# Attention over key chunks on eight cores: scores by pairs of heads, values behind the scores, the last sum in halves

## The chip, the cores and the metric

One Trainium2 chip, all 8 of its cores, each with its own share of the queries. The metric is device time in microseconds of the slowest core. Engines: TensorE (PE), VectorE (DVE), ScalarE (ACT), GpSimd (POOL), SyncE (SP).

## What is computed

```
xn  = layernorm(x)                                   # x: 4 batches x 1024 tokens x 128
q   = xn @ Wq.T            (8 heads of 32)
lat = xn @ Wkv_down.T      (64)
k, v = lat @ Wk_up.T, lat @ Wv_up.T
attn = softmax(q k' / sqrt(32)) v ;  attention = attn @ Wo.T
gates = two largest of softmax(xn @ router_w + router_b) over 9 experts (the ninth is xn itself)
ffn  = sum_e gate_e * gelu(xn @ w1_e) @ w2_e  +  gate_8 * xn
out  = x + attention + ffn
```

## The kernel before

Each core has 512 queries (W) of one batch and all 1024 keys of that batch. A first part (to about 88 us) normalizes and transposes x, makes q, k and v, runs the eight experts, and takes each query's largest score per head. It lays q and k out as stacked tiles `qst` and `kst` whose last row subtracts that maximum inside the score product.

The attention loop then has 16 steps, i = 0 to 15: two groups g of four heads (HG), and for each the eight chunks c of 128 keys (KC); i = 8 g + c. In a step

- PE makes the scores of four heads, keys on partitions and 512 queries along the free dimension, one matmul and one PSUM bank a head (`scores`, L760 to L776). The table ST cuts the four heads into parts: before, heads 0 and 1 in banks 0 and 1, head 2 in bank 4, head 3 in bank 5. Part p of step i waits until the exponential of the same part of step i-1 has read its banks (L768);
- ACT takes exponentials of each part into one of five tiles P (L410 to L414), one instruction a part;
- PE multiplies P by v (`values`, L790; two passes for each of four heads, side by side in columns), two steps behind;
- DVE adds the four heads' P up over the chunks into `sums` (`add_up`, L602). A sum waits for all parts of its step. The first chunk of a group needs no sum of its own, and the last chunk of group 1 is left out (LAST_SUMMED), so 13 sums are made, 7 in group 0 and 6 in group 1.

PE sums over the partitions with a product by ones (`denominators`, L801). DVE inverts the sums through two transposes for each half of the queries (`invert`, L570) and scales the values into `on`; PE projects (`project`, L815); DVE adds to the result and two transfers write it. For group 0 this stands inside the loop (denominators in step 10, inversion on DVE behind the second sum of group 1, projection in step 13), for group 1 behind it. The order on each engine is the order of the code; nothing is rescheduled.

In L818 to L834 PE's order in a step is part 0, part 1, the values of step i-2, part 2. The first scores (step 0) stand among the last experts, by FIRST_SCORES.

Of the kernel before, what the change touches and what calls it, by code (L numbers as in the profile page):

```python
# [9 lines left out]
W = B * T // CORES  # L10
TT = T // 128
OT = W // 128
G = 2
HG = H // G
KC = T // 128
FC = F // 128
S = E * FC
# [3 lines left out]
PB = 5  # L21
# [7 lines left out]
ALU = mybir.AluOpType  # L29
# [6 lines left out]
AUX = 4  # L36
PAIR = {("q",): 4, ("k", 0): 6, ("k", 1): 4, ("v", 0): 6, ("v", 1): 4}
WKV_BANK = 7
ST = ((0, (0, 1)), (4, (2,)), (5, (3,)))
NS = len(ST)  # L40
PS_O = (2, 6)
PS_D = ((3, 3), (3, 0))
# [20 lines left out]
    AT_STEP.setdefault(at, []).append(u)  # L63
AT_STEP[22] = [("turn", 0)]
TURN_1_AT = 1
FIRST_SCORES = {S + 1: (0,), S + 3: (1, 2)}
GATE_CHUNK = 2
ROUTE = {2: "probabilities", 3: "first", 4: "second"}

# [6 lines left out]
def build(nc, x_d, xT_d, w_d, kvw_d, const_d, out_d):  # L76
    gates_d = nc.dram_tensor("gates_d", (E1 * OT, 128), fp32, kind="Internal").ap()
    ctx = ExitStack()
    with ctx:
        def sb(name, shape, dt=fp32, at=ctx):  # L80
            return at.enter_context(nc.sbuf_tensor(name, shape, dt))

        def sem(name):
            return ctx.enter_context(nc.semaphore(name))
# [57 lines left out]
        P = [sb(f"P{i}", [128, HG, W]) for i in range(PB)]  # L142
        sums = sb("sums", [128, G, HG, W])
# [30 lines left out]
        st_ready, exp_done, pv_done = sem("st_ready"), sem("exp_done"), sem("pv_done")  # L174
        dve_sums, den_done = sem("dve_sums"), sem("den_done")
# [8 lines left out]
        LAST_SUMMED = (KC - 1, KC - 2)  # L184
        DENS = ((1, 1), (3, 5))

        def sums_upto(i):

            g, c = divmod(i, KC)
            return LAST_SUMMED[0] * g + max(c, 1)  # L190

        def split3(out, w_hi, w_lo, m_hi, m_lo, start=True, stop=True):

# [7 lines left out]
        HALF = (slice(0, W // 2), slice(W // 2, W))  # L201
# [107 lines left out]
        def _(act):  # L309
# [93 lines left out]
            for i in range(G * KC):  # L403
                if i < PB:

                    act.wait_ge(down_done, min(2 * i + 2, E) if i < 4 else E)
                if i >= PB:
                    act.wait_ge(pv_done, i - PB + 1)
                    act.wait_ge(dve_sums, sums_upto(i - PB))
                for j, (bank, heads) in enumerate(ST):  # L410
                    act.wait_ge(st_ready, NS * i + j + 1)
                    n = len(heads)
                    nc.scalar.activation(P[i % PB][:, heads[0]:heads[0] + n, :], psum[:, bank:bank + n, :], ACT.Exp,  # L413
                                         scale=SCALE).then_inc(exp_done, 1)  # L414
# [4 lines left out]
        def _(dve):  # L419
# [134 lines left out]
            for s in range(S + FC):  # L554
                e, c = divmod(s, FC)
# [46 lines left out]
            def add_up(i):  # L602
                g, c = divmod(i, KC)
                dve.wait_ge(exp_done, NS * (i + 1))
                if c > 1:
                    dve.wait_ge(dve_sums, sums_upto(i - 1))
                nc.vector.tensor_tensor(sums[:, g], (P[(i - 1) % PB] if c == 1 else sums[:, g])[:, :, :],  # L607
                                        P[i % PB][:, :, :], ALU.add).then_inc(dve_sums, 1)

            for i in range(G * KC):  # L610
                if i == TURN_1_AT:
                    unit("turn", 1)
                g, c = divmod(i - 1, KC)
                if 1 <= c <= LAST_SUMMED[g]:
                    add_up(i - 1)
                if i == KC + 3:
                    invert(0)
# [8 lines left out]
        def _(pe):  # L626
# [45 lines left out]
            def down(s):  # L672
                e, c = divmod(s, FC)
                if c == 0:
                    pe.wait_ge(w2_split, e + 1)
                    if e == 0:
                        pe.wait_ge(xlo_set, 3)
                    elif e == 1:
                        pe.wait_ge(shifted, 1)
                    else:  # L680
                        pe.wait_ge(yg_done, e - 1)
                out, w = psum[:, DOWN[e % 2], :], slice(128 * c, 128 * c + 128)
                if c in SPLIT:
                    pe.wait_ge(hlo_pool if SPLIT[c] == "pool" else hlo_dve, e + 1)
                    last = split3(out, w2_hi[:, e % 2, w], w2_lo[:, e % 2, w], h_hi[:, e % 2, c, :],
                                  h_lo[:, e % 2, c, :], c == 0, c == FC - 1)
                else:
                    pe.wait_ge(gelu_done, s + 1)
                    last = nc.tensor.matmul(out, w_f[:, e, F + 128 * c:F + 128 * c + 128], hf[:, e % 2, c, :],  # L689
                                            start=c == 0, stop=c == FC - 1)  # L690
                if c == FC - 1:
                    last.then_inc(down_done, 1)

            def wait_read(u):
                pe.wait_ge(aux_read, count(u))
# [64 lines left out]
            def scores(i, part):  # L760
                g, c = divmod(i, KC)
                bank, heads = ST[part]
                if c == 0 and part == 0:
                    pe.wait_ge(stacked[g], 16 * 6 * HG)
                    pe.wait_ge(ones_in, 16)
                    pe.wait_ge(max_in[g], 16)
                if i:
                    pe.wait_ge(exp_done, NS * (i - 1) + part + 1)  # L768
                elif part == 0:
                    pe.wait_ge(gelu_done, S)  # L770
                elif part == 1:
                    wait_read(LAST_MAX[1])
                for j, h in enumerate(heads):
                    last = nc.tensor.matmul(psum[:, bank + j, :], kst[:, g, h, 128 * c:128 * c + 128],  # L774
                                            qst[:, g, h, :], start=True, stop=True)
                last.then_inc(st_ready, 1)  # L776

            for s in range(S + FC):
# [6 lines left out]
                if s >= FC:  # L785
                    down(s - FC)
                for part in FIRST_SCORES.get(s, ()):
                    scores(0, part)

            def values(i):  # L790
                g, c = divmod(i, KC)
                pe.wait_ge(exp_done, NS * (i + 1))
                if i == 0:
                    pe.wait_ge(yg_done, E - 1)
                for h in range(HG):
                    rows = slice(HD * h, HD * h + HD)
                    last = nc.tensor.matmul(psum[rows, PS_O[g], :], v[:, c, 128 * g + HD * h:128 * g + HD * h + HD],  # L797
                                            P[i % PB][:, h, :], start=c == 0, stop=c == KC - 1, skip_group_check=True)
                last.then_inc(pv_done, 1)

            def denominators(g, c, bank, cols, first, last):  # L801

                if c == LAST_SUMMED[g]:
                    pe.wait_ge(dve_sums, sums_upto(KC * g + c))
                    src = sums[:, g]
                else:
                    pe.wait_ge(exp_done, NS * (KC * g + c + 1))
                    src = P[(KC * g + c) % PB]
                for h in range(HG):
                    rows = slice(HD * h, HD * h + HD)  # L810
                    end = nc.tensor.matmul(psum[rows, bank, cols], ones[:, 0:HD], src[:, h, cols], start=first, stop=last,
                                           skip_group_check=True)
                end.then_inc(den_done, 1)

            def project(g, j):  # L815
                pe.wait_ge(on_done, 2 * g + (2 if g == 0 else j + 1))
                return nc.tensor.matmul(psum[:, PS_OUT[j], HALF[j]], wo[:, D * g:D * g + D], on[:, g, HALF[j]],
                                        start=g == 0, stop=g == 1)  # L818

            for i in range(G * KC):  # L820
                for part in range(NS):

                    if i >= 2 and part == NS - 1:
                        values(i - 2)
                    if i:
                        scores(i, part)
                if i == TURN_1_AT:
                    unit("turn", 1)
                if i == KC + 2:
                    wait_read(("turn", 1))  # L830
                    denominators(0, KC - 1, PS_D[0][0], slice(0, W), True, True)
                if i == KC + 5:
                    project(0, 0)
                    project(0, 1)  # L834
            values(G * KC - 2)
            pe.wait_ge(den_turned, 2)
            pe.wait_ge(exp_done, NS * (G * KC - 1) + 1)
            for j in range(2):
                denominators(1, KC - 1, PS_D[1][j], HALF[j], True, False)
                denominators(1, KC - 2, PS_D[1][j], HALF[j], False, True)  # L840
# [39 lines left out]
```

## Time and profile before

| | us |
|---|---|
| timed runs | 135.81 and 137.26, median 136.53 |
| the profiled execution | 136.21 |
| its span, slowest core | 133.9 (cores 132.2 to 133.9) |
| busy in it: PE / DVE / ACT / POOL | 119.0 / 101.1 / 79.6 / 43.8 |

Times are counted from the start of the span. A busy PE is a row of pipelined matmuls: a matmul's record is longer than the distance to the next one's start, and it is the distance that counts.

### The profile page before, as it was taken

Reading aid. Unit: us, or ns where it says so; the run is one execution under the profiler, and the core shown is the slowest. Engines: PE = TensorE matmul, PEld = TensorE weight load, DVE = VectorE, ACT = ScalarE, POOL = GpSimd, SP = SyncE. Lnnn points to the kernel's source line nnn. Section 1 sums busy time; section 2 is a strip of 40 time slices with the busy share of each in tenths; the row PEclk is TensorE's granted clock in tenths of the full one; section 3 lists DMA queues with packets and bytes.
Section 4 is the critical chain, followed back from the end, with each engine's and each line's share of the span. In section 5 each row is a group of like instructions: output and inputs, shape, how many; then the busy total and the mean of one; then the engine's idle time right before and its main releaser. Section 6 shows DMA issues by size and latency. Waiting matters only on the chain.

```text
span 133.9 us, 1664 instructions; the slowest of 8 cores (132.2 to 133.9 us)
## 1 busy us (share of the span) xinstructions
PE 119.0 (89%) x575; PEld 68.0 (51%) x575; DVE 101.1 (75%) x125; ACT 79.6 (59%) x135; POOL 43.8 (33%) x43
## 2 busy tenths in 40 slices
PE   6995889999889999899789998699999999999571
PEld 6954656886545654555446563353434432453230
DVE  1642917497768969897786969893999989999882
ACT  4234994795381655528345375149999996979100
POOL 2022136062066766885816539315000000000000
PEclk9999555999999999999999999999999999999998
DMA  3999997300079999559800000000000000000002
GB/s 100 166 316 302 376 329 195 85 2 0 6 162 238 343 233 241 142 119 212 198 2 0 0 0 0 0 0 7 0 0 0 0 0 5 0 0 2 0 0 78
DMA packets 5815, 12.92 MB, mean 96 GB/s; under 512 B 1132, under 2 KB 2544, under 8 KB 5680
## 3 DMA queue, kind: packets, MB, share of 16 engines
q1 hardware_dynamic: 5248, 12.29, 33.7%
q10 hardware_dynamic: 560, 0.53, 1.9%
q8 instruction: 4, 0.07, 0.2%
q14 instruction: 3, 0.02, 0.1%
HBM read 7.78 MB, written 0.28 MB: 60 GB/s over the span
## 4 chain that ended last, share of the span: by engine, by line
PE 55%; DVE 24%; DMA 7%; ACT 6%; issue 4%; SPq 1%; DVEq 0%
DVE sums L607 10%; PE psum L194 10%; PE psum L689 9%; DVE halfmax L527 9%; PE psum L195 8%; PE psum L196 8%; PE psum L774 7%; DMA w_f<-w_dram 7%; PE psum L797 6%; PE psum L748 5%; ACT P L413 2%; DVE denT L579 1%; ACT L358 1%; ACT L353 1%; DVE rden L587 1%
## 5 line engine op out<-in xcount | busy, mean ns | idle before, releaser
L527 DVE TENSOR_REDUCE halfmax<-psum 128x4 f32<-128x2048 f32 x16 | 36.7, 2291 | 10.0 <-PE psum L748 10.0
L413 ACT ACTIVATE P<-psum 128x512 f32<-128x512 f32 (+1 forms) x48 | 32.8, 740 | 7.7 <-PE psum L774 6.7
L388 ACT ACTIVATE hf<-psum 128x512 f32<-128x512 f32 x32 | 19.1, 598 | 14.4 <-PE psum L196 14.4
L261 POOL TENSOR_TENSOR w_lo<-w_f,w_hi 128x512 fp32r<-128x512 f32 (+1 forms) x16 | 16.1, 1008 | 31.0 <-ACT w_hi L330 25.5
L607 DVE TENSOR_TENSOR sums<-sums,P 128x2048 f32<-128x2048 f32 x11 | 25.2, 2290 | 1.0
L194 PE MATMUL psum<-xhi,w_lo 128*128 128x512 f32 x32 | 19.3, 604 | 2.7 <-POOL w_lo L261 2.2
L774 PE MATMUL psum<-qst,kst 97*128 97x512 f32 x64 | 20.8, 434 | 0.3 <-ACT P L413 0.3
L774 PEld LDWEIGHTS psum<-qst,kst 97*128 97x128 f32 x64 | 11.0, 188 | 15.9 <-ACT P L413 14.2
L797 PE MATMUL psum<-P,v 128*32 128x512 f32 x128 | 17.0, 604 | 0.0
L689 PE MATMUL psum<-hf,w_f 128*128 128x512 f32 x32 | 17.0, 618 | 0.0
L387 ACT ACTIVATE h_hi<-psum 128x512 fp32r<-128x512 f32 x16 | 9.6, 599 | 11.3 <-PE psum L196 11.2
L277 POOL TENSOR_TENSOR acc<-acc,yg 128x512 f32<-128x512 f32 x8 | 12.6, 1571 | 10.3 <-DVE yg L551 9.9
L196 PE MATMUL psum<-xlo,w_hi 128*128 128x512 f32 x32 | 13.6, 425 | 0.0
L195 PE MATMUL psum<-xhi,w_hi 128*128 128x512 f32 x32 | 13.5, 422 | 0.0
L748 PE MATMUL psum<-k_hi,q_hi 32*128 32x512 f32 x64 | 8.1, 495 | 4.5 <-DVE halfmax L527 4.0
L194 PEld LDWEIGHTS psum<-xhi,w_lo 128*128 128x128 f32 x32 | 6.5, 202 | 7.7 <-issue 2.4
L261 POOL TENSOR_TENSOR h_lo<-hf,h_hi 128x512 fp32r<-128x512 f32 x8 | 10.2, 1278 | 0.0
L195 PEld LDWEIGHTS psum<-xhi,w_hi 128*128 128x128 f32 x32 | 6.6, 207 | 3.9 <-issue 3.1
L748 PEld LDWEIGHTS psum<-k_hi,q_hi 32*128 32x128 f32 x64 | 3.1, 181 | 10.7 <-DVE halfmax L527 6.2
L194 PE MATMUL psum<-h_hi,w_lo 128*128 128x512 f32 x16 | 7.6, 474 | 0.0
L196 PEld LDWEIGHTS psum<-xlo,w_hi 128*128 128x128 f32 x32 | 6.6, 205 | 1.7
L632 PE MATMUL psum<-ones 128*128 128x128 f32 x28 | 6.2, 410 | 1.1 <-DVE ones L428 1.1
(119 smaller groups left out, 148.2 us busy)
## 6 DMA issues: line engine op xcount, KB each, us to landing
w_f<-w_dram SPq DMA_DIRECT2D x8, 512.0 KB, 10.0
kst<-k_hi SPq DMA_DIRECT2D x16, 128.0 KB, 6.1
qst<-q_hi SPq DMA_DIRECT2D x16, 64.0 KB, 3.0
gbc<-gates_d SPq DMA_DIRECT2D x1, 1024.0 KB, 12.0
kst<-k_lo SPq DMA_DIRECT2D x8, 128.0 KB, 6.2
gbc<-gates_d SPq DMA_DIRECT2D x1, 768.0 KB, 8.9
qst<-q_lo SPq DMA_DIRECT2D x8, 64.0 KB, 2.8
gbc<-gates_d SPq DMA_DIRECT2D x1, 512.0 KB, 6.1
```

The source lines that it names most:

```text
L194: nc.tensor.matmul(out, w_lo, m_hi, start=start, stop=False)
L195: nc.tensor.matmul(out, w_hi, m_hi, start=False, stop=False)
L196: return nc.tensor.matmul(out, w_hi, m_lo, start=False, stop=stop)
L261: return nc.gpsimd.tensor_tensor(out, whole, high.bitcast(fp32), ALU.subtract)
L388: nc.scalar.activation(hf[:, e % 2, c, :], src, ACT.Gelu).then_inc(gelu_done, 1)
L413: nc.scalar.activation(P[i % PB][:, heads[0]:heads[0] + n, :], psum[:, bank:bank + n, :], ACT.Exp, scale=SCALE).then_inc(exp_done, 1)
L527: nc.vector.reduce_max(halfmax[:, g, kh, :, qt], psum[:, AUX:AUX + HG, :], AX.X).then_inc(aux_read, 1)
L607: nc.vector.tensor_tensor(sums[:, g], (P[(i - 1) % PB] if c == 1 else sums[:, g])[:, :, :], P[i % PB][:, :, :], ALU.add).then_inc(dve_sums, 1)
L689: last = nc.tensor.matmul(out, w_f[:, e, F + 128 * c:F + 128 * c + 128], hf[:, e % 2, c, :], start=c == 0, stop=c == FC - 1)
L748: last = nc.tensor.matmul(psum[:, AUX + h, :], q_hi[rows, g, 128 * qt:128 * qt + 128], k_hi[rows, g, W * kh:W * kh + W], start=True, stop= ...
L774: last = nc.tensor.matmul(psum[:, bank + j, :], kst[:, g, h, 128 * c:128 * c + 128], qst[:, g, h, :], start=True, stop=True)
L797: last = nc.tensor.matmul(psum[rows, PS_O[g], :], v[:, c, 128 * g + HD * h:128 * g + HD * h + HD], P[i % PB][:, h, :], start=c == 0, stop= ...
```

## The change

The table of parts has two entries, each with two heads and two banks (part 1: heads 2 and 3, banks 4 and 5), so an exponential is always 1024 wide and there are two a step, not three. In the loop PE makes both parts first and the values of step i-2 behind them. The denominators of group 0 and the projection, which stand at the end of a step, now lie between blocks of values and of scores. The last sum (step 14) is two instructions, one for each half of the queries, and each half's denominators wait for their half alone. One wait ahead of the last denominators is gone.

```diff
-ST = ((0, (0, 1)), (4, (2,)), (5, (3,)))
+ST = ((0, (0, 1)), (4, (2, 3)))
...
-FIRST_SCORES = {S + 1: (0,), S + 3: (1, 2)}
+FIRST_SCORES = {S + 1: (0,), S + 3: (1,)}
...
-        def sums_upto(i):
+
+        def sums_upto(i, half=0):
...
-            return LAST_SUMMED[0] * g + max(c, 1)
+            return LAST_SUMMED[0] * g + max(c, 1) + half
...
-                nc.vector.tensor_tensor(sums[:, g], (P[(i - 1) % PB] if c == 1 else sums[:, g])[:, :, :],
-                                        P[i % PB][:, :, :], ALU.add).then_inc(dve_sums, 1)
+                before = P[(i - 1) % PB] if c == 1 else sums[:, g]
+                for cols in HALF if (g, c) == (G - 1, LAST_SUMMED[G - 1]) else (slice(0, W),):
+                    nc.vector.tensor_tensor(sums[:, g, :, cols], before[:, :, cols], P[i % PB][:, :, cols],
+                                            ALU.add).then_inc(dve_sums, 1)
...
-                    pe.wait_ge(dve_sums, sums_upto(KC * g + c))
+                    pe.wait_ge(dve_sums, sums_upto(KC * g + c, cols.start // (W // 2)))
...
-                for part in range(NS):
-
-                    if i >= 2 and part == NS - 1:
-                        values(i - 2)
-                    if i:
+                if i:
+                    for part in range(NS):
                         scores(i, part)
+                if i >= 2:
+                    values(i - 2)
...
-            pe.wait_ge(exp_done, NS * (G * KC - 1) + 1)
```

On PE, around steps 10 and 11, before. L774 are score products, L797 values, L811 denominators, and the single score product is head 3 of step 10:

```order
L797 MATMUL psum<-P,v 32x512 x4
L774 MATMUL psum<-qst,kst 128x512
L811 MATMUL psum<-sums,ones 32x512 x4
L774 MATMUL psum<-qst,kst 128x512 x3
L797 MATMUL psum<-P,v 32x512 x4
```

The same place of the changed kernel (L777 scores, L800 values, L814 denominators):

```order
L777 MATMUL psum<-qst,kst 128x512 x4
L800 MATMUL psum<-P,v 32x512 x4
L814 MATMUL psum<-sums,ones 32x512 x4
L777 MATMUL psum<-qst,kst 128x512 x4
L800 MATMUL psum<-P,v 32x512 x4
```

Head 3's product stood behind the values of its step and now stands ahead of them; the denominators follow the values at once.

On ACT, the exponentials of the steps that write P0 and P1, with what they wait for, before:

```order
L413 ACTIVATE P0<-psum 128x1024 [waits st_ready,dve_sums,pv_done]
L413 ACTIVATE P0<-psum 128x512 [waits st_ready] x2
L413 ACTIVATE P1<-psum 128x1024 [waits st_ready,dve_sums,pv_done]
L413 ACTIVATE P1<-psum 128x512 [waits st_ready] x2
```

and in the changed kernel:

```order
L414 ACTIVATE P0<-psum 128x1024 [waits st_ready,dve_sums,pv_done]
L414 ACTIVATE P0<-psum 128x1024 [waits st_ready]
L414 ACTIVATE P1<-psum 128x1024 [waits st_ready,dve_sums,pv_done]
L414 ACTIVATE P1<-psum 128x1024 [waits st_ready]
```

The two narrow exponentials of a step became one wide one that starts when both products are there.

On DVE, the end of group 1 of the changed kernel, with the waits; before, the two halves were one 128x2048 row with the same waits:

```order
L610 TENSOR_TENSOR sums<-sums,P 128x2048 [waits dve_sums,exp_done] x3
L610 TENSOR_TENSOR sums<-sums,P 128x4x256 [waits dve_sums,exp_done]
L610 TENSOR_TENSOR sums<-sums,P 128x4x256
L580 STREAM_TRANSPOSE denT<-psum 128x256 [waits den_done]
```

The second half waits for nothing, and the transpose behind it needs the first half's denominators alone.

## Rows read from the trace of the kernel before

**Rows 1.** The page, 40 slices of the span: granted clock of PE, in tenths of full speed.
```profile
PEclk9999555999999999999999999999999999999998
```
**Rows 2.** Stretches: length, busy us of PE, PEld, DVE, ACT, POOL; granted clock, DMA share, GB/s.
```profile
13.40:23.40 10.00, 8.78 (x21) 5.91 (x22) 6.21 (x14) 8.28 (x15) 3.83 (x4) 0.50 0.90 301
92.90:109.50 16.60, 16.60 (x96) 6.52 (x94) 15.97 (x7) 16.00 (x24) 0.00 (x0) 1.00 0.01 1
...
124.40:131.60 7.20, 4.45 (x52) 1.81 (x44) 5.75 (x11) 0.16 (x1) 0.00 (x0) 1.00 0.00 0
```
**Rows 3.** The chain that ended last: start, length, engine and line.
```profile
108.71 0.44 PE psum L774
...
109.17 0.61 ACT P L413
...
109.81 2.31 DVE sums L607
```
**Rows 4.** VectorE in order of time: start, length, what; idle before it, by whom.
```profile
92.83 2.29 DVE L607 TENSOR_TENSOR sums<-P 128x2048 f32<-128x2048 f32 x1 [0.95 <-ACT P L413]
95.22 14.27 DVE L607 TENSOR_TENSOR sums<-sums,P 128x2048 f32<-128x2048 f32 x6
109.81 2.29 DVE L607 TENSOR_TENSOR sums<-P 128x2048 f32<-128x2048 f32 x1 [0.31 <-ACT P L413]
112.20 2.29 DVE L607 TENSOR_TENSOR sums<-sums,P 128x2048 f32<-128x2048 f32 x1
114.41 0.44 DVE L579 STREAM_TRANSPOSE denT<-psum 128x256 f32<-128x256 f32 x1
...
117.19 9.46 DVE L607 TENSOR_TENSOR sums<-sums,P 128x2048 f32<-128x2048 f32 x4
127.41 0.45 DVE L579 STREAM_TRANSPOSE denT<-psum 128x256 f32<-128x256 f32 x1 [0.76 <-PE psum L811]
...
128.50 0.41 DVE L579 STREAM_TRANSPOSE denT<-psum 128x256 f32<-128x256 f32 x1
```
**Rows 5.** TensorE in order of time, neighbours of one kind merged.
```profile
97.03 1.06 PE L797 MATMUL psum<-P,v 128*32 128x512 f32 x8
98.02 1.21 PE L774 MATMUL psum<-qst,kst 97*128 97x512 f32 x4
...
112.19 0.96 PE L774 MATMUL psum<-qst,kst 97*128 97x512 f32 x3
```
**Rows 6.** TensorE, single score products, from narrow stretches.
```profile
89.61 0.40 PE L774 MATMUL psum<-qst,kst 97*128 97x512 f32 x1
...
91.87 0.50 PE L774 MATMUL psum<-qst,kst 97*128 97x512 f32 x1 [0.30 <-ACT P L413]
92.21 0.40 PE L774 MATMUL psum<-qst,kst 97*128 97x512 f32 x1
...
95.90 0.50 PE L774 MATMUL psum<-qst,kst 97*128 97x512 f32 x1
96.24 0.40 PE L774 MATMUL psum<-qst,kst 97*128 97x512 f32 x1
96.47 0.39 PE L774 MATMUL psum<-qst,kst 97*128 97x512 f32 x1
```
**Rows 7.** ScalarE, single exponentials, from narrow stretches.
```profile
90.78 1.03 ACT L413 ACTIVATE P<-psum 128x1024 f32<-128x1024 f32 x1
92.16 0.63 ACT L413 ACTIVATE P<-psum 128x512 f32<-128x512 f32 x1
...
94.84 1.02 ACT L413 ACTIVATE P<-psum 128x1024 f32<-128x1024 f32 x1
95.76 0.59 ACT L413 ACTIVATE P<-psum 128x512 f32<-128x512 f32 x1
...
113.03 1.02 ACT L413 ACTIVATE P<-psum 128x1024 f32<-128x1024 f32 x1 [1.14 <-PE psum L774]
```
**Rows 8.** VectorE's narrow operations, grouped by line and shape: count, busy us, mean ns.
```profile
L599 DVE TENSOR_TENSOR on<-psum,rden 128x256 f32<-128x256 f32 x4 | 1.4, 396 | 0.0
```

## The prediction

> **What bounds the kernel now.** The time to explain is the profiled execution's own, 136.21 us: a span of 133.9 us and 2.3 us around it. It lies between the two timed runs (135.81 and 137.26, median 136.53). I first read the page's slices: in the attention loop (88 to 126 us) PE's granted clock is 0.9 or more [rows 1]. The busy time by stage has PE full, 16.60 of 16.60 us from 92.9 to 109.5, but also VectorE at 15.97 and ScalarE at 16.00 [rows 2]. Three engines are near full, so shares don't tell which one sets the end. The chain does: before 109.8 it runs through the loop's matmuls, at 109.17 it passes an exponential, and from 109.81 to 126.65 it is VectorE alone [rows 3, 4].
>
> So I read VectorE in order of time [rows 4]. In group 0 it waits for the exponentials of step 1 until 92.83 and then makes seven sums of 2.29 us, one each 2.40 us (95.22 + 14.27 = 109.49 is their end). Group 1's first sum waits for the exponentials of step 9 (0.31 us) and starts at 109.81. Then nothing of PE or ScalarE holds VectorE until its last sum ends, 117.19 + 9.46 = 126.65. Now it waits 0.76 us for PE's sums over partitions and starts the first transpose at 127.41. The rest is a fixed tail: transposes, scaling, projection, output. The end is therefore the start of group 1's first sum, plus VectorE work, plus one wait. An edit to the loop counts only as far as it moves step 9's exponentials; beyond that VectorE's 2.40 us a step hides it.
>
> **The loop in detail.** PE repeats four score products and one block of values every 2.12 us (scores start at 95.90 and at 98.02, with the values at 97.03 between them) [rows 5, 6]. ScalarE starts a 512-wide exponential 0.92 us after a 1024-wide one (94.84, 95.76), 0.10 before the wide one's end [rows 7]; its three records of 1.02 and twice 0.59, less that overlap each, are 1.90 us a step. PE, without idle time, sets the pace.
>
> Below, S0, E0 are scores and exponentials of heads 0 and 1, S1, E1 those of heads 2 and 3, V the values.
>
> **Part 1: exponentials by pairs.** It removes 16 instructions. Two wide ones, 0.92 each with the same overlap, are 1.84 us a step, not 1.90: 0.06 saved on an engine that is not the bound, so nothing. What it costs is readiness. S1 of the next step now waits for the end of E1, and that is the end of all four heads; before, heads 2 and 3 gave back their banks one by one. The first cost is at the start: heads 2 and 3 of step 0 begin when both products are there. The second starts at 89.61 and takes 0.40 [rows 6], so E1(0) starts at 90.04 (0.02 behind its product, as 109.17 stands behind 108.71 + 0.44 [rows 3]); two more at 0.92 each put E1(1) at 91.88 and, 1.03 long, its end at 92.92, against 92.16 + 0.63 = 92.79 before [rows 7]. VectorE starts 0.13 us later; alone, the 0.31 us wait absorbs that. The turn of group 1's maxima now stands behind S1(1) on PE and slips behind two products; its reader on VectorE, ahead of the first sum, needs well under a microsecond of the wait before 92.95, and SP's one transfer behind that has until step 8, where the maxima are needed: nothing.
>
> **Part 2: values behind all four products.** No instruction is added: PE still goes from scores to values and back once a step, so its own 2.12 us stay. What is queued behind a waiting S1 is new: V, then the next step's S0, which ScalarE waits for. I follow this ring from the end of E1(i):
> - end of E1(i) to S1(i+1): 0.06 (90.78 + 1.03 = 91.81; PE resumes at 91.87 [rows 6, 7]).
> - S1's first product to its second, after a wait: 0.34 (91.87 to 92.21 [rows 6]).
> - second product to V: 0.33. A score block of 1.13 us (95.90 to 97.03 [rows 5, 6]) less 0.34 (95.90 to 96.24) and two of 0.23 (96.24 to 96.47).
> - V to S0(i+2): 0.99 (97.03 to 98.02 [rows 5]).
> - S0(i+2) to E0(i+2): 0.84. The row for it is 112.19 on PE and 113.03 on ScalarE, idle until then [rows 5, 7].
> - E0 to E1: 0.92; E1 itself: 1.02 [rows 7].
>
> The sum is 4.50 us for two steps, 2.25 a step. PE's own work gives 4.25 for two, ScalarE's 3.68. The ring is longest and sets the pace: one step passes without a wait, the next has S1 wait some 0.25 us. From E1(1) to E1(9) there are four rings: 92.92 + 4 x 4.50 = 110.92. VectorE is free for group 1 at 109.6, waits, and starts at 110.95 (0.03 later, as 92.83 behind 92.79), not 109.81. **Term 1: +1.14 us.** Its bounds come from the nearest rows. If PE keeps 2.12 us, E1(9) ends at 92.92 + 8 x 2.12 = 109.88, and the term is +0.10. If even that wait vanishes, VectorE starts at about 109.7: -0.1. Two 1024-wide exponentials back to back don't occur before; I took 0.92 because the row beside it is a wide one followed by a narrow one. The dear bound is no overlap, 1.02 and 0.06, which adds 0.16 a ring, 0.64 in all: +1.8. "ScalarE: Activation LUTs" in the Trainium skill (What ACT_TABLE_LOAD costs) gives 186 ns plus 0.833 ns an element, with 93 ns of overlap; by that estimate the spacing would be 0.95 and the term +0.1 larger, while the rows show 0.92.
>
> Between group 1's first and last sum VectorE has 14.55 us (109.81 to 126.65 - 2.29 = 124.36 [rows 4]), unchanged if the exponentials stay ahead. They do: step 10's are needed at 110.95 + 2.40 = 113.35 and end at 110.92 + 2.12 = 113.04, the closest; from step 11 on, the 2.78 us of VectorE's inversion (114.41 to 117.19) put ScalarE further ahead. The denominators and the projection of group 0, which now stand behind a whole block of values, fall into that slack as well.
>
> **Part 3: the last sum in halves.** The transposes need the denominators of one half of the queries at a time. Before, both waited for the whole sum: from its start at 124.36 to the transpose at 127.41 are 3.05 us. Now the first half's products run on PE while VectorE makes the second half. A 256-wide operation takes about 0.40 us [rows 8], a 2048-wide one 2.29, that is 1.055 ns an element, so a half of 1024 takes 1.21. With no wait of its own an operation starts 0.08 us before the end of the one before it (114.41 against 112.20 + 2.29 = 114.49 [rows 4]). Two halves to the transpose: 1.21 - 0.08 + 1.21 - 0.08 = 2.26. The first half's denominators are ready 1.21 + 0.76 = 1.97 us after the start, in time. (The wait that leaves PE's program there asked for an exponential that the denominators' own wait covers: nothing.) The second's come 0.76 us after the second half's end, the second transpose is 1.09 us behind the first: some 0.2 us to spare (127.41 to 128.50 [rows 4]). **Term 2: -0.79 us**, from -0.95 (halves of exactly 1.145) to -0.63 (no overlap).
>
> **Sum:** 136.21 + 1.14 - 0.79 = 136.56, so 136.6 us: the tail's gain is spent on the loop.
>
> One rule speaks to this trade. "Perfetto Trace Analysis" in the Trainium skill (Optimizing Scalar/DVE Operations) says that where ScalarE isn't saturated but holds other engines up, instructions should be broken up, and grouped where it is saturated. The ring above is the first case, part 1 does the second; by that rule the loop loses. No row of this profile shows how much.
>
> **The rivals.**
> - *The loop keeps PE's pace* (S1's weights come early enough, or an exponential releases its banks sooner than its recorded end): +0.10 - 0.79 gives 135.5. For it: before, PE never waited, though E0's end (94.84 + 1.02 = 95.86) and the next product into its bank (96.24) lay only 0.38 apart [rows 6, 7]. Against: at PE's pace E1 would end 0.84 + 0.92 + 1.02 = 2.78 us after its step's S0 begins, and the next S1 is due at 2.12 + 0.34 + 0.23 = 2.69, before that end.
> - *Wide exponentials don't overlap:* ring 4.66, 136.21 + 1.78 - 0.79 = 137.2.
> - *The split doesn't do what it says:* if PE reaches the first half's denominators late, because exponentials of step 15 or two blocks of values stand ahead of them, the wait of 0.76 us stays and the sum is 136.21 + 1.14 = 137.35. Against: E1(15) comes six steps of 2.25 behind 110.92, and at most 2 x 0.99 later for the denominators (a block like the values') and the projection (shorter), 126.4; the half sum ends at 110.95 + 14.55 + 1.21 = 126.71.
> - *PE's clock falls (slower):* the loop now has a pause of 0.25 us in every second step. The rows show the clock at 0.50 from 13.4 to 23.4 us with PE busy 8.78 of 10 [rows 2]. At half clock the ring's 2.4 us of PE work double; ten microseconds of it, as there, are over two rings, +5 us: about 142. It decides from a ring of 5.1 us on (term 1 above 3.5). Against: from 124.4 to 131.6 PE, waiting for VectorE, works 4.45 of 7.20 us and its clock stays at 1.00 [rows 2].
>
> **How the numbers follow.** Forecast 0.50, PE's pace 0.24, no overlap 0.16, split without effect 0.05, clock 0.05. The time is the forecast's, 136.6. The range takes in PE's pace with its low bound (136.21 - 0.1 - 0.79 = 135.3) and the case without overlap (137.2, 137.4 with the dear split). A measurement of this kernel tells about 2% from no change, 2.7 us. Only the clock case is that much slower; none reaches 2% faster, since even VectorE without any wait gives -0.9 us. So faster 0.02, same 0.92, slower 0.06.
>
> **What would show it.** Right: PE's blocks alternate between 2.1 and 2.4 us with score products waiting for exponentials; VectorE's wait ahead of group 1's first sum grows from 0.31 to about 1.3 us; its gap ahead of the first transpose of group 1 is gone; the two half sums take 1.2 us each. Wrong: values blocks 2.12 us apart and the wait still near 0.3 (135.5), or 1024-wide exponentials over 1.0 us apart (137.2). The prediction fails if anything outside the loop moves.

## The result and the profile after

| | before | after |
|---|---|---|
| timed runs, median in us | 136.74 (26 runs) | 138.67 (27 runs) |
| the profiled execution | 136.21 | 138.76 |
| its span, slowest core | 133.9 | 136.6 |
| the other cores | 132.2 to 133.5 | 136.4 and six from 132.7 to 133.9 |

The ratio is 1.0089, with an interval of 1.0055 to 1.0124: slower, by less than the 2% that counts as a change, and above the predicted range. The ratio leaves out executions that lie more than 1.5% above the fastest of their kernel, which here also drops some of the effect itself, so medians stand beside every ratio (138.67 / 136.74 = 1.014); executions of 146 us and more, which the kernel before has too and in which the cores of one die run long together, are in no count of cores below.

The spans of the cores come first. Two of eight are 2.5 us and more longer than the rest, one on each die:

```profile
core 0: 136.6 us, clock 0.957
core 1: 133.6 us, clock 0.969
core 2: 133.9 us, clock 0.956
...
core 4: 136.4 us, clock 0.957
```

The mean clock hides the difference; it lies in one stretch. This is the page (core 0), the granted clock in 40 slices:

```profile
span 136.4 us, 1649 instructions; the slowest of 8 cores (132.7 to 136.6 us)
...
PEclk9999975799999999999999999997799999999997
```

Slices 28 and 29 (92 to 99 us) fall to 0.7; before, they were at 0.9 [rows 1]. So an ordinary core and a core with that fall have to be read apart.

**An ordinary core.** Core 2, VectorE in order of time (start, length, operation; idle time before it and its releaser in brackets):

```profile
92.73 2.29 DVE L610 TENSOR_TENSOR sums<-P 128x2048 f32<-128x2048 f32 x1 [0.67 <-ACT P L414]
95.13 14.27 DVE L610 TENSOR_TENSOR sums<-sums,P 128x2048 f32<-128x2048 f32 x6
110.72 2.29 DVE L610 TENSOR_TENSOR sums<-P 128x2048 f32<-128x2048 f32 x1 [1.31 <-ACT P L414]
...
118.09 9.53 DVE L610 TENSOR_TENSOR sums<-sums,P 128x2048 f32<-128x2048 f32 x5
127.54 0.44 DVE L580 STREAM_TRANSPOSE denT<-psum 128x256 f32<-128x256 f32 x1
```

From group 0's first sum to group 1's it takes 110.72 - 92.73 = 17.99 us; before it was 109.81 - 92.83 = 16.98 [rows 4]. The wait ahead of group 1's first sum grew from 0.31 to 1.31. From there to the first transpose it takes 16.82, before 17.60, and the wait of 0.76 ahead of the transpose is gone. On the five cores without the fall (2, 3, 5, 6, 7) the first stretch is 17.99 to 18.01, the second 16.82 or 16.83.

**A core with the fall.** Core 0, the same view:

```profile
93.87 2.29 DVE L610 TENSOR_TENSOR sums<-P 128x2048 f32<-128x2048 f32 x1 [0.67 <-ACT P L414]
96.27 2.29 DVE L610 TENSOR_TENSOR sums<-sums,P 128x2048 f32<-128x2048 f32 x1
99.89 11.88 DVE L610 TENSOR_TENSOR sums<-sums,P 128x2048 f32<-128x2048 f32 x5 [1.33 <-ACT P L414]
113.42 2.29 DVE L610 TENSOR_TENSOR sums<-P 128x2048 f32<-128x2048 f32 x1 [1.65 <-ACT P L414]
...
130.24 0.44 DVE L580 STREAM_TRANSPOSE denT<-psum 128x256 f32<-128x256 f32 x1
```

There is a new wait of 1.33 us ahead of the third sum, and 0.3 more ahead of group 1's: 113.42 - 93.87 = 19.55, that is 1.55 us more than on an ordinary core. Why it is late shows in its stretches (length, busy us and count of PE, PEld, DVE, ACT, POOL, granted clock, DMA share, GB/s):

```profile
91.00:94.00 3.00, 2.07 (x8) 0.79 (x7) 0.61 (x3) 3.00 (x4) 2.21 (x2) 1.00 0.00 0
94.00:97.40 3.40, 3.40 (x12) 0.99 (x12) 3.30 (x2) 1.83 (x2) 0.00 (x0) 0.51 0.03 7
97.40:101.00 3.60, 3.60 (x20) 1.31 (x22) 2.27 (x2) 2.90 (x4) 0.00 (x0) 0.99 0.00 0
```

PE works 2.07 of 3.00 us, and then for 3.4 us at half its clock: 12 matmuls there, where core 2 makes 23 in the same stretch. Core 1 shows the same from 91.2 to 94.6. Core 1 still ended at 133.6, because it entered the loop early (first sum at 90.91). Cores 0 and 4 entered it some 1 us later than core 2 (93.87 and 93.59 against 92.73); the late entry and the fall together make up their 136.6 and 136.4. The late entry is there ahead of every instruction that the change touched: PE's first products behind the experts start at 89.91 on core 0 and at 88.76 on core 2, and from there to VectorE's first sum both take 3.96 or 3.97 us (before, 88.98 and 3.85). It isn't the change's own either: in the split alone, below, first sums start between 90.63 and 94.51. Why cores enter at such different times stays open.

What PE did before the fall is seen on core 2, which has the same pauses and kept its clock (PE in order of time):

```profile
88.76 1.49 PE L777 MATMUL psum<-qst,kst 97*128 97x512 f32 x4
90.91 0.73 PE L777 MATMUL psum<-qst,kst 97*128 97x512 f32 x2 [0.66 <-ACT P L414]
91.47 0.28 PE L761 MATMUL psum<-ident,qmax 128*16 128x128 f32 x1
91.82 0.73 PE L777 MATMUL psum<-qst,kst 97*128 97x512 f32 x2
92.75 0.73 PE L777 MATMUL psum<-qst,kst 97*128 97x512 f32 x2 [0.20 <-ACT P L414]
93.42 1.07 PE L800 MATMUL psum<-P,v 128*32 128x512 f32 x8
...
95.54 1.06 PE L800 MATMUL psum<-P,v 128*32 128x512 f32 x8
...
97.90 1.06 PE L800 MATMUL psum<-P,v 128*32 128x512 f32 x8
...
100.02 1.06 PE L800 MATMUL psum<-P,v 128*32 128x512 f32 x8
```

Step 1 has no values yet to fill the time, and in step 2 the values of step 0 now stand behind S1. So S1 of either step waits for an exponential: 0.66 and 0.20 us, where before there was one wait of 0.30 [rows 6]. From then on, blocks of values start 2.12 and 2.36 us apart by turns: the ring. Its pause of 0.24 us in every second step shows only in these distances; the matmuls' records cover it, and the clock stays up (core 2):

```profile
100.00:105.00 5.00, 5.00 (x33) 1.67 (x32) 4.79 (x3) 4.37 (x5) 0.00 (x0) 1.00 0.00 0
```

### The profile page after: what moved, and what is told of

The parts are those of the page before. It is cut to its first block, busy times and chain, and to the rows that moved or that the text cites. A ratio compares the mean times of both kernels' runs of the same rounds, so it can differ in the third digit from the quotient of the medians.

```text
span 136.4 us, 1649 instructions; the slowest of 8 cores (132.7 to 136.6 us)
## 1 busy us (share of the span) xinstructions
PE 120.3 (88%) x575; PEld 66.6 (49%) x575; DVE 101.6 (74%) x126; ACT 78.0 (57%) x119; POOL 43.8 (32%) x43
## 4 chain that ended last, share of the span: by engine, by line
PE 54%; DVE 23%; ACT 9%; DMA 7%; issue 4%; SPq 1%; DVEq 0%; ACTq 0%
DVE sums L610 10%; PE psum L195 9%; PE psum L692 9%; DVE halfmax L528 8%; PE psum L196 8%; PE psum L197 8%; PE psum L777 8%; DMA w_f<-w_dram 7%; PE psum L800 6%; PE psum L751 5%; ACT P L414 3%; DVE denT L580 1%; ACT L359 1%; ACT L354 1%; ACT w_hi L331 1%
## 5 line engine op out<-in xcount | busy, mean ns | idle before, releaser
L414 ACT ACTIVATE P<-psum 128x1024 f32<-128x1024 f32 x32 | 31.1, 1022 | 12.3 <-PE psum L777 12.2
L610 DVE TENSOR_TENSOR sums<-sums,P 128x2048 f32<-128x2048 f32 (+1 forms) x12 | 25.3, 2112 | 2.3 <-ACT P L414 1.3
L777 PE MATMUL psum<-qst,kst 97*128 97x512 f32 x64 | 22.2, 451 | 0.9 <-ACT P L414 0.8
L195 PE MATMUL psum<-xhi,w_lo 128*128 128x512 f32 x32 | 18.8, 586 | 4.3 <-ACT hf L389 2.8
L777 PEld LDWEIGHTS psum<-qst,kst 97*128 97x128 f32 x64 | 10.5, 194 | 17.3 <-ACT P L414 15.4
L800 PE MATMUL psum<-P,v 128*32 128x512 f32 x128 | 17.7, 631 | 0.0
L197 PE MATMUL psum<-xlo,w_hi 128*128 128x512 f32 x32 | 13.1, 410 | 0.0
L196 PE MATMUL psum<-xhi,w_hi 128*128 128x512 f32 x32 | 13.0, 408 | 0.0
L456 DVE TENSOR_TENSOR h_lo<-hf,h_hi 128x512 fp32r<-128x512 f32 x8 | 6.7, 832 | 0.0
```

What stands on the lines that cost most here:

```text
L195: nc.tensor.matmul(out, w_lo, m_hi, start=start, stop=False)
L196: nc.tensor.matmul(out, w_hi, m_hi, start=False, stop=False)
L197: return nc.tensor.matmul(out, w_hi, m_lo, start=False, stop=stop)
L610: nc.vector.tensor_tensor(sums[:, g, :, cols], before[:, :, cols], P[i % PB][:, :, cols], ALU.add).then_inc(dve_sums, 1)
```

## The experiments

A core "with the fall" is one whose granted clock is near 0.5 for some 3.4 us at the start of the loop. This shows in profiled executions alone; of the others there are only the spans of the cores. There a span of over 136.0 us is called a late core below: 17 of 27 executions of the changed kernel have one (20 of their 216 spans), of the kernel before 2 of 105 in the experiments. Late cores and falls are not the same. A fall does not always make a late core (core 1 above), and a core that enters late can be one without a fall, the more so in a kernel whose loop or tail is longer for every core. So these counts compare only kernels with the same time from first sum to first transpose, as the changed kernel and its filled versions have (34.8 us).

### Filling PE's pauses

Does the clock make the loss? Five 128 x 128 products of ones, whose results nobody reads, go ahead of the score products that wait (e1).

```diff
+FILL = {(1, 1): 3, (2, 0): 1, (2, 1): 1}
...
+            def fill(n):
+                for _ in range(n):
+                    nc.tensor.matmul(psum[:, PS_OUT[0], 0:128], ones[:, :], ones[:, :], start=True, stop=True)
...
+                        fill(FILL.get((i, part), 0))
                         scores(i, part)
```

> The changed kernel with five extra 128x128 products of ones on PE in the waits of steps 1 and 2 (three ahead of S1(1), one ahead of S0(2), one ahead of S1(2)); they write a bank nobody reads then. Theory C (PE's pauses at the loop's start let its clock fall to 0.5 for some microseconds on one or more of the eight cores, and the slowest core carries it): the granted clock stays at 1.00 on all cores from 88 to 128 us, no core's span is over 135.3 us, and the time is that of the ring alone, a ratio to before of about 1.003. Theory R (the ring of 4.5 us for two steps is what costs, the clock is incidental): as the changed kernel, about 1.009 or more, since the ring is untouched.

Measured: 137.82 us, ratio 1.004 (1.0006 to 1.0074), median before 137.11. No late core in 11 executions. The clock is at 1.00 on all eight cores of the profile, and the ring is untouched: 18.0 us from first sum to first sum. One part of the expectation missed: two cores of that profile had spans of 136.0 and 135.8, over the 135.3 given, since they entered the loop late (first sums at 94.82 and 94.63).

The unchanged kernel and the filled one went once more, side by side on one chip.

> The changed kernel once more, beside the next three on one chip. Theory C: in some of its eight cores (three of eight in the first profile) the granted clock is 0.5 for a stretch at the loop's start, and such a core has about 1.2 us of extra wait ahead of VectorE's third sum; elsewhere VectorE's first sum to its last transposes takes 34.8 us, against 34.6 before. Ratio 1.009 or more.

> The changed kernel with the five extra products in the waits of steps 1 and 2, as in e1, now beside the changed kernel itself. Theory C: 1.00 of the clock on all cores through the loop, and 0.5 to 1.5 us under the changed kernel on the same chip (ratio to before 1.002 to 1.005). If the clock is incidental: no difference between the two.

Measured: the changed kernel 139.09 (1.0085, 1.0038 to 1.0131), with a late core in 8 of 12 executions; the filled one 137.49 (1.0037, 1.0002 to 1.0073), with none in 12; before 137.11. Of the loss of 139.09 - 137.11 = 2.0 us the pauses make 139.09 - 137.49 = 1.6; ring and tail together make the other 0.4. In the profile of the filled kernel PE is busy throughout the loop's start and the clock is at 1.00 on all eight cores (90 to 98 us, core 2):

```profile
90.00:98.00 8.00, 8.00 (x46) 3.93 (x48) 5.55 (x4) 7.17 (x8) 1.83 (x2) 1.00 0.01 1
```

The same stretch of the unfilled one, on the one core of its profile that fell (core 2):

```profile
90.00:98.00 8.00, 7.69 (x30) 2.76 (x30) 4.98 (x4) 5.77 (x6) 1.28 (x1) 0.79 0.01 3
```

Which of the pauses is it? One run fills the first alone, one the two behind it.

```diff
-FILL = {(1, 1): 3, (2, 0): 1, (2, 1): 1}
+FILL = {(1, 1): 3}
```

```diff
-FILL = {(1, 1): 3, (2, 0): 1, (2, 1): 1}
+FILL = {(2, 0): 1, (2, 1): 1}
```

> The changed kernel with extra products of ones in its first wait alone: three ahead of S1(1), none in step 2. If that wait (0.7 us, the longest) brings the clock down: as the filled kernel, granted clock 1.00 on all cores through the loop, median about 137.5 and ratio 1.002 to 1.005. If it takes the later waits too, falls remain: ratio 1.005 to 1.009.

> The changed kernel with extra products in step 2 alone: one ahead of S0(2), one ahead of S1(2), none ahead of S1(1). If the wait ahead of S1(1) brings the clock down: as the changed kernel, ratio 1.008 or more, a median near 139 and falls on some cores. If the total of pauses counts: between the filled and the changed kernel, 1.004 to 1.008.

Measured: 137.91 (1.0077, 1.004 to 1.0114) with a late core in 1 of 11 executions, and 137.41 (1.0021, 0.9981 to 1.0061) with none in 12; before 136.83 beside them, itself with 1 of 20. No core fell in either profile. So neither pause by itself brought the clock down there; falls were seen only where both stood. For the first filling the evidence is divided: its ratio lies where the expectation put falls that remain, its profile and its late cores speak against them. The second still has the pause of 0.66 and keeps its clock (core 7):

```profile
90.00:98.00 8.00, 7.34 (x38) 3.50 (x36) 5.49 (x6) 6.25 (x8) 2.56 (x2) 1.00 0.01 3
```

The 0.5 us between the two medians is not explained.

The same can be tried with real work: values of step 0, whose exponentials are long done, go between the two score parts of step 2.

```diff
+                        if i == 2 and part:
+                            values(0)
                         scores(i, part)
-                if i >= 2:
+                if i > 2:
```

> The changed kernel with one block moved: the values of step 0 stand between the two score parts of step 2, as before; everything else as changed. They fill PE's wait ahead of S1(2) with products that are needed anyway. Theory C: the pauses at the loop's start shrink from three to two, so the clock stays at 1.00 on all or nearly all cores and the time is that of the filled kernel, ratio 1.002 to 1.005; the ring stays, VectorE's wait ahead of group 1's first sum at 1.2 to 1.3 us. If the wait ahead of S1(1) alone (0.7 us) brings the clock down, as often as in the changed kernel: ratio 1.009 or more.

Measured: 138.25 (1.0034, 0.9986 to 1.0082), before 137.13, a late core in 4 of 12: in between. It takes the second pause away, but it leaves the first and makes a new one of 0.64 us ahead of S1(3) (core 0, PE):

```profile
90.22 0.73 PE L777 MATMUL psum<-qst,kst 97*128 97x512 f32 x2 [0.66 <-ACT P L414]
...
94.64 0.73 PE L777 MATMUL psum<-qst,kst 97*128 97x512 f32 x2 [0.64 <-ACT P L414]
```

So the edit did not shrink three pauses to two, as the expectation has it: PE is idle for longer in all than in the changed kernel. Still no core fell in its profile, so the sum of idle time alone does not decide. From first sum to first sum it needs 18.2 us, so it is no remedy.

### Each part by itself

The pairs and the new order without the split (the first two parts of the change):

> The changed kernel without the split of the last sum (parts 1 and 2 alone). Both theories: VectorE's wait of 0.76 us ahead of the first transpose is back, so 0.8 us over the changed kernel: a ratio to before of about 1.015. If the split is worth nothing (rival): the same as the changed kernel, 1.009.

Measured: 139.61 (1.0103, 1.0059 to 1.0147), before 137.11, a late core in 7 of 10; two cores of the profile fell. By the medians that is 2.5 us over before, where the changed kernel had 2.0 on another chip, so some 0.5 in the time for the 0.8 expected. The wait that the split removes is back (core 0, VectorE):

```profile
117.82 9.46 DVE L607 TENSOR_TENSOR sums<-sums,P 128x2048 f32<-128x2048 f32 x4
128.04 0.45 DVE L579 STREAM_TRANSPOSE denT<-psum 128x256 f32<-128x256 f32 x1 [0.76 <-PE psum L811]
```

The pairs alone, in the old order (values ahead of the last part) and with a whole last sum:

```diff
-ST = ((0, (0, 1)), (4, (2,)), (5, (3,)))
+ST = ((0, (0, 1)), (4, (2, 3)))
-FIRST_SCORES = {S + 1: (0,), S + 3: (1, 2)}
+FIRST_SCORES = {S + 1: (0,), S + 3: (1,)}
```

> The kernel before with exponentials by pairs alone: values still stand between the two score parts, the last sum is whole. The ring is gone (S1 has no block of values behind it that S0 waits for), so theory R: PE's pace of 2.12 us a step, step 9's exponentials at about 109.9, ratio 1.000 to 1.002. Theory C: S1(1) still waits for the whole of E1(0), with PE idle for about 0.9 us, but values(0) fill the wait ahead of S1(2): fewer falls of the clock than in the changed kernel, ratio between 1.000 and 1.008.

Measured: 138.39 (1.0089, 1.0056 to 1.0122), before 137.11, a late core in 4 of 8. The theory behind the prediction put the ring down to the order and expected hardly a loss; that was wrong. In its profile the loss is not the clock's: no core fell, and the three late cores entered the loop late (first sums at 94.31 to 94.64). There is one pause, of 0.64 us, ahead of S1(1). VectorE of core 2:

```profile
92.71 2.29 DVE L607 TENSOR_TENSOR sums<-P 128x2048 f32<-128x2048 f32 x1 [0.67 <-ACT P L413]
95.29 14.27 DVE L607 TENSOR_TENSOR sums<-sums,P 128x2048 f32<-128x2048 f32 x6 [0.28 <-ACT P L413]
110.73 2.29 DVE L607 TENSOR_TENSOR sums<-P 128x2048 f32<-128x2048 f32 x1 [1.17 <-ACT P L413]
```

110.73 - 92.71 = 18.02, the same as with both parts. And PE of that core, blocks of values:

```profile
92.47 1.07 PE L797 MATMUL psum<-P,v 128*32 128x512 f32 x8
...
94.59 1.06 PE L797 MATMUL psum<-P,v 128*32 128x512 f32 x8
...
96.89 1.07 PE L797 MATMUL psum<-P,v 128*32 128x512 f32 x8
...
99.01 1.06 PE L797 MATMUL psum<-P,v 128*32 128x512 f32 x8
```

2.12, 2.30, 2.12: the mirror image of the ring. In this order S0 of the next step waits for E0 (in the longer step it starts at 96.23, and E0 ended at 95.16 + 1.02 = 96.18), then the values and S1 follow, then E1 and again E0. With two parts, a block of values stands behind one wait or behind the other, in either order that was tried.

The new order alone, with three parts:

> The kernel before with values behind all score products alone: three parts, three exponentials a step, the last sum whole. The ring by rows: 0.05 + 0.11 + 0.33 + 0.99 + 0.84 + 0.92 + 0.48 + 0.60 = 4.32 us for two steps, 2.16 a step: theory R gives about +0.3 us, ratio 1.002. Theory C: values(0) come behind the waits for all exponentials of step 1, as in the changed kernel, but these waits are shorter (512-wide exponentials give their banks back one by one): fewer falls than there, ratio 1.002 to 1.008.

Measured: 137.38 (1.0044, 1.001 to 1.0079), before 137.11, a late core in 2 of 12. VectorE of core 2:

```profile
92.66 2.29 DVE L607 TENSOR_TENSOR sums<-P 128x2048 f32<-128x2048 f32 x1 [0.95 <-ACT P L413]
...
109.98 2.29 DVE L607 TENSOR_TENSOR sums<-P 128x2048 f32<-128x2048 f32 x1 [0.65 <-ACT P L413]
```

17.32 from first sum to first sum, 0.34 more than before, where the pairs cost 1.04. No core of the profile fell.

The split alone, on the kernel before (e7):

```diff
+        def sums_upto(i, half=0):
+            return LAST_SUMMED[0] * g + max(c, 1) + half
...
+                for cols in HALF if (g, c) == (G - 1, LAST_SUMMED[G - 1]) else (slice(0, W),):
...
+                    pe.wait_ge(dve_sums, sums_upto(KC * g + c, cols.start // (W // 2)))
```

> The kernel before with the last sum in halves alone (part 3). The loop is untouched, so VectorE's wait ahead of group 1's first sum stays at 0.3 us; the wait of 0.76 us ahead of the first transpose goes: -0.8 us, ratio 0.994, no core with a lower clock in the loop. If the tail's gain were lost elsewhere: 1.000.

Measured: 136.72 (0.9967, 0.9934 to 0.9999), before 137.11, no late core in 12. It is the fastest version found. VectorE of core 2:

```profile
109.00 2.29 DVE L609 TENSOR_TENSOR sums<-P 128x2048 f32<-128x2048 f32 x1 [0.31 <-ACT P L413]
...
116.38 9.53 DVE L609 TENSOR_TENSOR sums<-sums,P 128x2048 f32<-128x2048 f32 x5
125.82 0.44 DVE L579 STREAM_TRANSPOSE denT<-psum 128x256 f32<-128x256 f32 x1
```

16.82 from group 1's first sum to the transpose, as in the changed kernel. The median over all cores of all executions is 0.85 us shorter (132.55 against 133.4), the median time only 0.4, where 0.8 was expected: the slowest of eight gained less than the typical one.

### Pauses without the pairs

The fastest version, with its narrow exponentials, made to pause: in steps 1 and 2 the later parts wait for all exponentials of the step before, and the values of step 0 stand behind step 2's scores.

```diff
+                    if i in (1, 2) and part:
+                        pe.wait_ge(exp_done, NS * i)
                     if i:
                         scores(i, part)
+                if i == 2:
+                    values(0)
```

> e7 with longer waits on PE in steps 1 and 2 only: score parts 1 and 2 of step 1 wait for all exponentials of step 0, those of step 2 for all of step 1, and the values of step 0 stand behind them; narrow exponentials, from step 3 on the order of before. Theory C: PE's pauses at the loop's start are those of the changed kernel, so on one to three of eight cores the granted clock falls to 0.5 near the loop's start and these cores lose 1 to 1.5 us; ratio about 1.000, slowest cores as in the changed kernel. Theory R (only the ring of wide exponentials costs): the waits cost at most 0.3 us at step 9, ratio 0.994 to 0.996, no lower clock.

Measured: 137.01 (0.9998, 0.9966 to 1.0031), before 137.11. Two cores of its profile, 90 to 98 us; core 6:

```profile
90.00:98.00 8.00, 7.20 (x29) 2.46 (x28) 4.91 (x4) 5.99 (x10) 2.07 (x2) 0.79 0.01 3
```

Core 7:

```profile
90.00:98.00 8.00, 7.20 (x37) 2.72 (x39) 5.49 (x5) 7.28 (x12) 2.33 (x2) 1.00 0.01 3
```

Both are idle for the same 0.80 us, and one falls. So pauses there can bring the clock down without the wide exponentials too; that is one core of eight in one profile. But the second half of the expectation missed: no execution of 12 had a late core. Core 6 waited 1.59 us ahead of its third sum and had a span of 134.8; from first sum to first sum the others take 17.45 and the tail has the split's gain. The time can't tell what the falls cost here: it is 0.3 us over the split alone, and every core's loop is 0.47 us longer.

### One sum less

Built on the split: P of the last two steps goes to PE's sums over partitions, VectorE makes one sum less, and group 0's denominators are made later.

```diff
-        LAST_SUMMED = (KC - 1, KC - 2)
-        DENS = ((1, 1), (3, 5))
+        LAST_SUMMED = (KC - 1, KC - 3)
+        DENS = ((1, 1), (4, 7))
...
+                denominators(1, KC - 2, PS_D[1][j], HALF[j], True, False)
+                denominators(1, KC - 3, PS_D[1][j], HALF[j], False, False)
+                denominators(1, KC - 1, PS_D[1][j], HALF[j], False, True)
```

> A version meant to beat both: order and exponentials of the kernel before, the last sum in halves, and one sum less on VectorE (step 14 too is left to PE, which sums P of steps 14 and 15 over the partitions itself). VectorE sets the end in the loop, so 2.4 us leave it; PE gets 0.9 us more in the tail (two more products of 0.43 us), behind the exponentials of step 15 that end at 124.56 in the profile of before. From there: denominators to about 126.1, first transpose 0.5 us sooner than in e7, second 0.3 us sooner. Both theories: ratio 0.992 to 0.996; if VectorE alone set the end, 0.98.

Measured: 137.03 (0.9984, 0.9945 to 1.0024), before 137.13: nothing gained. VectorE of core 1:

```profile
116.27 7.13 DVE L609 TENSOR_TENSOR sums<-sums,P 128x2048 f32<-128x2048 f32 x4
125.37 0.45 DVE L579 STREAM_TRANSPOSE denT<-psum 128x256 f32<-128x256 f32 x1 [1.97 <-PE psum L813]
```

VectorE ends at 123.40 and waits 1.97 us for PE, which is now the later of the two: from first sum to transpose it is 33.46 us, with the split alone 33.80, so of the 2.3 us of the sum taken out 0.3 are left, where 0.5 was expected. On two cores (0 and 2) the time from the first transpose to the end is 8.7 us, not 6.6. The engines' work there takes as long as on the others; the second output transfer took 3.9 us from issue to landing, on cores 1 and 3 1.8. Why it did stays open.

## Why the prediction was wrong

**What bounds the kernel** was right. Group 1's first sum, VectorE's work behind it and one wait set the end. The split alone moved the transpose by 0.78 us, that wait of 0.76 and 0.02 more.

**The ring's size** was right, its cause in part wrong. Forecast was 18.00 us from first sum to first sum (110.95 against 92.95), measured 17.99 to 18.01. PE's blocks alternate between 2.12 and 2.36 us, 4.48 for two steps (forecast 4.50), and the wait is 1.31. But the prediction gave the ring to part 2 and nothing to part 1 beyond the 0.13 us at the start. The pairs alone cost 1.04 us, the order alone 0.34, both together 1.01: they don't add up, since either one puts a block of values behind a wait for an exponential. By this reading pairs are costly because S1 then waits for both heads, and neither order of PE mends that. The forecast fits the two parts together; for the pairs alone the same reasoning expected nearly nothing, so the right number was in part luck.

"Perfetto Trace Analysis" in the Trainium skill (Optimizing Scalar/DVE Operations) says that breaking up may help where ScalarE isn't saturated but holds others up; it is put there as a possibility, not as a rule that must hold. The trace agrees: the pairs alone, which are the opposite, cost 1.04 us.

**Term 2** was right: -0.78, forecast -0.79; a half sum takes 1222 ns (1.21). (Its low bound was worked out wrongly: two halves of 1.145, each 0.08 less, make 2.13 and -0.92, not -0.95. No other number hangs on it.) The trace's group for it, core 2:

```profile
L610 DVE TENSOR_TENSOR sums<-sums,P 128x1024 f32<-128x1024 f32 x2 | 2.4, 1222 | 0.1
```

**The sum** of the terms, +0.35, was right for a core whose clock stays up. From PE's first products behind the experts to the first transpose of the tail, core 0 before took 127.41 - 88.98 = 38.43 us (the transpose in [rows 4], the products below), core 2 of the changed kernel 127.54 - 88.76 = 38.78: +0.35. In the time, with the pauses filled, it is +0.4 on one chip and +0.7 on the other (137.82 against 137.11).

```profile
88.98 2.47 PE L774 MATMUL psum<-qst,kst 97*128 97x512 f32 x6
```

**The base** was low. The sum was added to one execution of 136.21, and the median of 26 is 136.74; that is 0.53 of the 2.1 us between 136.6 and 138.67. The rest is 138.67 - 136.74 - 0.35 = 1.58, about what filling the pauses gave back on another chip (1.6).

**The step that failed** is the rival "PE's clock falls". It was given 0.05 and set aside with the stretch of 124.4 to 131.6, where PE is idle for over a third of the time and its clock stays at 1.00 [rows 2]. Three things in that step were wrong:
- the place. It looked at the steady loop's pause of 0.25 us in every second step. That pause is there and the clock stays at 1.00 with it. The pauses that matter are in steps 1 and 2, where no values stand ahead of S1. The start of E1(0), 90.04, stood in its working, and S1(1) waits for the end of that exponential, but the idle time of PE until then was never worked out;
- the price. It took ten microseconds at half clock and +5 us. By its own terms a ring of 4.5 us that is 2.4 longer fits 1.4 times into ten microseconds, not over twice, which makes +3.5. Measured are 3.4 us at half clock, and 1.55 us on the core that it meets;
- the count of cores. The sum was made for one core, the metric is the slowest of eight. What makes few cores late (20 of 216 spans) does so in most executions (17 of 27); the pauses moved the median by 1.6 us, as much as one fallen core lost.

A stretch elsewhere in the trace in which PE idles and keeps its clock did not show what PE would do here.

"TensorE: Matmul & The Clock Gate" in the Trainium skill (A second HAM failure mode: psum-queue depth-cycling) tells of a kernel in which short idle times between groups of matmuls made the clock go back and forth between its two levels. The trace agrees at the start of the loop, with one fall and one return (0.51 for 3.4 us on core 0), and differs in the steady loop, where the pauses of 0.24 us left it at 1.00.

## What to carry to other kernels

Where two engines hand banks to and fro, follow the ring through both of them and through what is queued behind the wait, for every order in which the work could stand; the number of separate hand-backs can decide, not the order. Work out idle time of TensorE at the start of a loop by itself, where the pipeline has nothing yet to fill it: a few small products without use gave back 1.6 us here and lengthened nothing that the profile shows. Fill such a pause and compare, before a loss is put down to it. With a metric of the slowest of eight cores, a rare event on one core is a common one in the time.

## What was not expected of the hardware

Waits of 0.66 and 0.20 us within two microseconds can be followed by 3.4 us at half of TensorE's clock (1.2 instead of 2.4 GHz), and it varies: with the same pauses 3 of 8 cores fell in one profile of the changed kernel, 1 of 8 in another, and two cores with 7.20 of 8.00 us busy went different ways in the paused version of the split.

Over all profiles, the four with both pauses (the changed kernel twice, the same without the split, the paused split) have a fall at the loop's start on 7 of 32 cores; the ten others (the kernel before, the filled versions, the moved values of step 0, the pairs, the order and the split alone, one sum less) have none on 80. Among these ten are one pause of 0.64 or 0.66 us alone, the pause of 0.20 alone, and two of 0.66 and 0.64 us that start 4.4 us apart. How pauses add up, and why only some cores fall, stays open.
